# Attention in double steps: four shift matmuls together, row scores and values in turn

**Profiler page.** One profiled execution on the slowest core, in us unless ns is written; L12 is line 12 of the kernel. 1 busy time (PEld: TensorE's weight loads), 2 busy tenths in 40 slices (PEclk: granted clock), 3 DMA queues, 4 the chain that ended last, 5 costly groups with the idle time before them and its releaser, 6 DMA issues.

```text
span 2887.1 us, 52280 instructions; the slowest of 8 cores (2868.5 to 2887.1 us)
## 1 busy us (share of the span) xinstructions
PE 2776.9 (96%) x19122; PEld 1526.4 (53%) x19122; DVE 1356.3 (47%) x2325; ACT 1038.3 (36%) x1550; POOL 337.2 (12%) x294
## 2 busy tenths in 40 slices
PE   4999999999999999999998998999999899999999
PEld 3644455555555555544444445555464555646776
DVE  4655877677777777754444611212121121212555
ACT  3555566666666666661112011111111111111000
POOL 3200000000000000012231100001000010101211
PEclk8999999999999999999999999999999999999999
DMA  9999999986546546443568959677795978758996
GB/s 265 153 117 120 119 148 110 111 100 111 91 86 118 110 96 118 80 97 140 189 201 268 322 196 323 244 290 249 253 314 225 314 253 286 261 222 293 329 316 241
DMA packets 77524, 569.01 MB, mean 197 GB/s; under 512 B 32592, under 2 KB 32864, under 8 KB 45152
## 3 DMA queue, kind: packets, MB, share of 16 engines
q0 software_dynamic: 31920, 420.81, 62.0%
q1 hardware_dynamic: 45360, 144.85, 14.0%
HBM read 600.37 MB, written 210.76 MB: 281 GB/s over the span
## 4 chain that ended last, share of the span: by engine, by line
PE 88%; DMA 5%; DVE 2%; issue 2%; ACT 1%; POOL 0%; DVEq 0%; ACTq 0%; POOLq 0%; SPq 0%
PE pp L1347 18%; PE pb L1280 10%; PE pp L1251 9%; PE pb L1347 9%; PE pb L1304 8%; PE pp L1328 8%; PE pp L1147 8%; PE pp L1268 6%; PE pp L1151 6%; PE pb L1251 4%; DMA w1b<-s_w,widx 3%; DMA xin<-x 2%; PE pp L1116 1%; DMA w1b<-s_w 1%; PE pp L1358 1%
## 5 line engine op out<-in xcount | busy, mean ns | idle before, releaser
L720 DVE TENSOR_REDUCE mx<-pb 128x1 f32<-128x512 f32 x1024 | 659.4, 686 | 259.2 <-PE pb L1280 258.5
L985 ACT ACTIVATE et<-pp 128x1024 bf16<-128x1024 f32 x512 | 524.0, 1023 | 313.7 <-PE pp L1151 302.3
L1304 PE MATMUL pb<-kv,et 128*128 128x129 bf16 x4096 | 326.9, 222 | 9.7 <-ACT raw L981 4.7
L1304 PEld LDWEIGHTS pb<-kv,et 128*128 128x128 bf16 x4096 | 274.1, 98 | 97.2 <-issue 23.0
L1280 PE MATMUL pb<-kv,q 128*128 128x512 bf16 x1024 | 314.2, 387 | 3.2 <-DVE mx L720 2.8
L1147 PE MATMUL pp<-q,kv 128*128 128x512 bf16 x1024 | 307.5, 382 | 6.6 <-issue 4.2
L1251 PE MATMUL pp<-w2b,h 128*128 128x512 bf16 x1312 | 294.6, 382 | 3.5 <-DMA w2b<-s_w,widx 2.0
L1347 PE MATMUL pp<-xtb,w3b 128*128 128x256 bf16 (+2 forms) x1920 | 282.6, 308 | 2.7 <-issue 2.7
L1347 PE MATMUL pp<-xtb,w1b 128*128 128x512 bf16 (+2 forms) x1760 | 270.8, 315 | 12.1 <-DMA w1b<-s_w,widx 10.8
L1328 PE MATMUL pp<-xnt,wsl 128*128 128x512 bf16 x1152 | 253.0, 380 | 0.7 <-DMA wsl<-wkp 0.7
L1347 PEld LDWEIGHTS pp<-xtb,w3b 128*128 128x128 bf16 x1920 | 178.2, 98 | 101.1 <-issue 2.8
(11 more groups left out here) (226 smaller groups left out, 2419.9 us busy)
## 6 DMA issues: line engine op xcount, KB each, us to landing
s_out<-base SPq DMA_DIRECT2D x43, 1024.0 KB, 10.3
s_w<-w1p POOLq DMA_DIRECT2D x9, 4096.0 KB, 32.2
s_w<-w3p POOLq DMA_DIRECT2D x9, 4096.0 KB, 31.3
s_w<-w2p POOLq DMA_DIRECT2D x9, 4096.0 KB, 29.3
xin<-x SPq DMA_DIRECT2D x16, 1024.0 KB, 27.9
xres<-x SPq DMA_DIRECT2D x16, 1024.0 KB, 7.9
s_xmid<-xres SPq DMA_DIRECT2D x16, 1024.0 KB, 3.8
y<-base SPq DMA_DIRECT2D x16, 1024.0 KB, 10.8
```

What stands on the lines that cost most here:

```text
L720: ve.tensor_reduce(R.mx[n // 16 % 2][:, n % 16:n % 16 + 1], R.pb[4 + n % 2][:, 0:512], AX.X, ALU.max).then_inc(S.v_max, 1)
L985: sc.activation(R.et[u % 2][:, st * 1024:(st + 1) * 1024], R.pp[st % 2][:, :], AF.Exp, scale=1.0 / HD).then_inc(S.a_e, 1)
L1304: mm = te.matmul(R.pb[6][:, 0:VW], R.et[u % 2][:, kc * 512 + qt * 128:kc * 512 + (qt + 1) * 128], R.vtm[:, g, kc, :], start=(kc == 0), sto ...
```

**Old kernel.**

- time, median of 3 runs: 2894.48 us (2892.7 to 3181.13)
- the profiled execution: 2888.11 us, span 2887.1 us on its slowest core
- spans of the 8 cores: 2868.5 to 2887.1 us
- TensorE matmul / weight load busy: 2776.9 us (96%) / 1526.4 us (53%)
- VectorE / ScalarE busy: 1356.3 us (47%) / 1038.3 us (36%)
- chain that ended last: TensorE 88%, DMA 5%, VectorE 2%
- row scores (L1280), 1024 matmuls: 314.2 us busy, 3.2 us idle before them
- row maxima (L720), 1024: 659.4 us busy, 686 ns each, 259.2 us idle before them
- TensorE busy and granted clock, 1000 to 1200 us: 199.87 of 200 us, 1.00

**Computes.**

```python
scores = jnp.einsum('bqhd,bkhd->bhqk', q, k_exp) * hd ** (-0.5)
attn = jax.nn.softmax(scores, axis=-1)
out = jnp.einsum('bhqk,bkhd->bqhd', attn, v_exp).reshape(b, s, d)
return out @ wo + bo
```

**Modification.** The 8 steps of a unit become 4 double steps. In each, TensorE runs the two key score matmuls of the even step (they open its two banks), the two shift matmuls that close them, two shift matmuls that open the banks of the odd step, and the two key score matmuls that close those. The four shift matmuls read four groups of 32 rows (before: two groups, used in every step), so VectorE now fills all four column groups of `mt`. Then the four row score matmuls and the sixteen value matmuls follow in turns of one and four. The first value matmuls of a unit wait for half of its exponentials instead of all.

```diff
--- before.py
+++ after.py
@@ -724,7 +724,7 @@
 def shift_cols(ve, own, R, S, u, part):
 
     cols = R.mt[u % 2][:].rearrange("p (j r w) -> p j r w", j=4, r=4)
-    nm = R.nm[:].unsqueeze(2).broadcast_to([128, 4, 2])
+    nm = R.nm[:].unsqueeze(2).broadcast_to([128, 4, 4])
     if part == 0:
         ve.wait_ge(S.v_max, 16 * (u + 1))
         ge(ve, S.v_mt, u)
@@ -733,10 +733,10 @@
     elif part == 1:
         own.wait()
         ge(ve, S.p_mt, u - 1)
-        own.mark(ve.tensor_copy(cols[:, :, 0:2, 0], nm))
+        own.mark(ve.tensor_copy(cols[:, :, :, 0], nm))
     else:
         own.wait()
-        ve.tensor_tensor(cols[:, :, 0:2, 1], nm, cols[:, :, 0:2, 0], ALU.subtract).then_inc(S.v_mt, 1)
+        ve.tensor_tensor(cols[:, :, :, 1], nm, cols[:, :, :, 0], ALU.subtract).then_inc(S.v_mt, 1)
 
 
 def rope(ve, own, R, S, m):
@@ -1130,45 +1130,45 @@
 
     te.wait_ge(S.v_v, 16)
     turn_shift(te, R, S, 0)
-    for u in range(UNITS + 2):
+    for u in range(UNITS):
+        g = u // 4 // (H // G)
+        for k in range(4):
+            a, b = 2 * k, 2 * k + 1
+            if u == 0 and k == 0:
+                te.wait_ge(S.a_ev, NKQ - 2)
+            if k == 0:
+                te.wait_ge(S.a_sh, u + 1)
+            ge(te, S.a_e, 8 * u + a - 1)
+            key_scores(te, R, u, g, a, start=True, stop=False)
+            add_shift(te, R, u, a, start=False, stop=True).then_inc(S.p_s, 1)
+            if u == 0 and k == 0:
+                te.wait_ge(S.a_ev, NKQ)
+            ge(te, S.a_e, 8 * u + b - 1)
+            add_shift(te, R, u, b, start=True, stop=False)
+            key_scores(te, R, u, g, b, start=False, stop=True).then_inc(S.p_s, 1)
+            if k == 2 and u + 1 < UNITS:
+                turn_shift(te, R, S, u + 1)
+            if k == 3 and u >= 2:
+                turn_normed(te, R, S, u)
+            if k == 0 and u + 2 < UNITS:
+                te.wait_ge(S.v_out, 8 + 4 * ((u + 2) // 4 + 1))
+            for i in range(4):
+                if u + 2 < UNITS:
+                    score_rows(te, R, S, 16 * (u + 2) + 4 * k + i)
+                if u > 0:
+                    values(te, R, S, u - 1, k, i)
+    for u in range(UNITS, UNITS + 2):
         if u == UNITS:
             te.wait_ge(S.a_ao, UNITS - 3)
             te.wait_ge(S.wo_ld, 16)
-        g = u // 4 // (H // G)
-        for st in range(8):
-            if u < UNITS:
-                if u == 0 and st < 2:
-                    te.wait_ge(S.a_ev, NKQ - 2 + 2 * st)
-                if st == 0:
-                    te.wait_ge(S.a_sh, u + 1)
-                ge(te, S.a_e, 8 * u + st - 1)
-                for i in range(2):
-                    kc = 2 * st + i
-                    te.matmul(R.pp[st % 2][:, i * 512:(i + 1) * 512],
-                              R.kt[g][:, kc * 128:(kc + 1) * 128],
-                              R.q[:, u * 512:(u + 1) * 512], start=True, stop=False)
-                for i in range(2):
-                    mm = te.matmul(R.pp[st % 2][:, i * 512:(i + 1) * 512], R.onesb[32 * i:32 * i + 32, :],
-                                   R.sh[u % 2][32 * i:32 * i + 32, :], start=False, stop=True)
-                mm.then_inc(S.p_s, 1)
-            if u + 2 < UNITS:
-                if st == 0:
-                    te.wait_ge(S.v_out, 8 + 4 * ((u + 2) // 4 + 1))
-                for n in range(16 * (u + 2) + 2 * st, 16 * (u + 2) + 2 * st + 2):
-                    score_rows(te, R, S, n)
-            if 1 <= u <= UNITS:
-                values(te, R, S, u - 1, st)
-            if u == UNITS and st in (1, 3, 5) or u == UNITS + 1 and st == 0:
-                out_proj(te, R, S, 0, st // 2 if u == UNITS else 3)
-            if st == 4 and u + 1 < UNITS:
-                turn_shift(te, R, S, u + 1)
-            if st == 6 and u >= 2:
-                te.wait_ge(S.q_nm, u - 1)
-                te.wait_ge(S.a_sh, min(u + 2, UNITS))
+        for k in range(4):
+            if u == UNITS:
                 for i in range(4):
-                    mm = te.transpose(R.pb[7][:, :].bitcast(BF16)[:, 512 + i * 128:640 + i * 128],
-                                      R.aon[u % 2][:, i * 128:(i + 1) * 128], R.idb[:])
-                mm.then_inc(S.p_ao, 1)
+                    values(te, R, S, u - 1, k, i)
+            if u == UNITS and k < 3 or u == UNITS + 1 and k == 0:
+                out_proj(te, R, S, 0, k if u == UNITS else 3)
+            if k == 3:
+                turn_normed(te, R, S, u)
 
     te.wait_ge(S.rc_ld, 32)
     te.wait_ge(S.gw_ld, 16)
@@ -1292,19 +1292,47 @@
     mm.then_inc(S.p_mt, 1)
 
 
-def values(te, R, S, u, st):
-
-    qt, half = divmod(st, 2)
+def key_scores(te, R, u, g, st, start, stop):
+
+    for i in range(2):
+        kc = 2 * st + i
+        mm = te.matmul(R.pp[st % 2][:, i * 512:(i + 1) * 512], R.kt[g][:, kc * 128:(kc + 1) * 128],
+                       R.q[:, u * 512:(u + 1) * 512], start=start, stop=stop)
+    return mm
+
+
+def add_shift(te, R, u, st, start, stop):
+
+    for i in range(2):
+        r = 32 * (2 * (st % 2) + i)
+        mm = te.matmul(R.pp[st % 2][:, i * 512:(i + 1) * 512], R.onesb[r:r + 32, :],
+                       R.sh[u % 2][r:r + 32, :], start=start, stop=stop)
+    return mm
+
+
+def turn_normed(te, R, S, u):
+
+    te.wait_ge(S.q_nm, u - 1)
+    te.wait_ge(S.a_sh, min(u + 2, UNITS))
+    for i in range(4):
+        mm = te.transpose(R.pb[7][:, :].bitcast(BF16)[:, 512 + i * 128:640 + i * 128],
+                          R.aon[u % 2][:, i * 128:(i + 1) * 128], R.idb[:])
+    mm.then_inc(S.p_ao, 1)
+
+
+def values(te, R, S, u, qt, part):
+
     a = 4 * u + qt
     g = u // 4 // (H // G)
-    if half == 0:
+    if part == 0:
         ge(te, S.a_raw, a)
-        te.wait_ge(S.a_e, 8 * u + 8)
-    for kc in range(8 * half, 8 * half + 8):
+    if part % 2 == 0:
+        te.wait_ge(S.a_e, 8 * u + (4 if qt == 0 and part == 0 else 8))
+    for kc in range(4 * part, 4 * part + 4):
         mm = te.matmul(R.pb[6][:, 0:VW],
                        R.et[u % 2][:, kc * 512 + qt * 128:kc * 512 + (qt + 1) * 128],
                        R.vtm[:, g, kc, :], start=(kc == 0), stop=(kc == 15))
-    if half == 1:
+    if part == 3:
         mm.then_inc(S.p_av, 1)
 
 
```

**Outcome.** Change in run time: +0.67%.

The ratio of the changed kernel to the kernel before is 1.0067, 95% interval [1.0047, 1.0087]: slower by 0.7%, about 19 us. Its undisturbed runs took 2910.8 to 2917.4 us, against 2892.7 to 2894.5 us. (In some runs of both kernels the cores of one die had a lower clock, and the median over all runs of the changed kernel, 3213.86 us, lies among these; they are left out of the ratio.)

A forecast was written before the change was run, and what follows sets the result against it. TensorE, never still in attention, was taken to set the pace, now waiting for row maxima: double steps of 3.59 against 3.52 us, +17 us over 248, less 3 us in the last two units, giving 2908 us, range 2882 to 2942.

The forecast's parts named there:

- The four shift matmuls share the array: Attention, TensorE: a double step loses one shift stretch, 0.32 us and about 0.08 more, falling bare from 3.52 to about 3.12 us.
- Scores 2 and 3 wait for maxima 0 and 1: Row score burst on two banks: score 3 comes at 1.85 us after score 0 instead of 1.35, so TensorE stands 0.5 us.
- the release: Before score 3, after maximum 1 ends: semaphore and weight load, estimated at about 0.07 us.
- the sum: Double step in attention: 1.29 (keys and shifts) + 1.85 + 0.45 = 3.59 us, against 3.52.
- In sum +17 us over 248 double steps: Attention units with row scores, 62 x 4 double steps: 3.59 us each against 3.52 adds 17 us.
- less 3 us in the last two units: Last two attention units, without row scores: 8 double steps x 0.4 give back 3 us.
- ScalarE doesn't bind: Attention: ScalarE has two exponentials of 1.02 us and small copies in 3.6 us, so it sets no limit.
- The way to the other side: Maxima release banks earlier or burst hides: 256 x 0.4 = 102 us won, 2792 us; chance 0.14 for over 2% faster.

**Why the prediction was right.**

The forecast was 2908 us, a small loss; the undisturbed runs took 2911 to 2917 us, and the ratio is 1.0067 [1.0047, 1.0087]. The main cause of the outcome is a wait that the new order of TensorE's work makes: four row score matmuls come in one burst, have two banks, and each bank is free only when VectorE has taken the maximum. Each double step loses 0.57 us there, more than the 0.4 us that it gains from the four shift matmuls in one pass. Three runs show it. With the maxima shortened to 128 of 512 columns and nothing else changed, the scores stood 0.46 us apart and the undisturbed unit fell from 15.11 to 12.92 us (ratio 0.9796). The same shortening in the kernel before left its unit at 14.55 us (0.9963). With all work kept and only the four scores moved apart in TensorE's order, the unit was 12.87 us (0.9803).

Point by point:

- The four shift matmuls share the array, and without a wait the double step falls from 3.52 to about 3.12 us: right. The four started within 0.01 us of each other, keys and shifts took 1.30 us (predicted 1.29), and with the maxima shortened the double step was 3.12 us. With the second pair put back on the first pair's row groups, each double step took 0.21 us more, 53 us in all. The Trainium skill, "TensorE: Matmul & The Clock Gate", section "The mechanism", says that matmuls in different row groups of the array overlap and start about 4 ns apart; the traces agree, with 0.33 us to the next group of matmuls for four row groups and 0.54 us for two used twice.
- Scores 2 and 3 wait for maxima 0 and 1, and TensorE stands 0.5 us a double step: right in mechanism; the stand is 0.57 us. The mis-sized term is the release, from the end of a maximum to the start of the next score: taken as 0.07 us, an estimate that no row gave, measured 0.15 us (maximum 1 ended at 1003.74 + 1.29 = 1005.03, score 3 began at 1005.18). So the double step was 3.67 us and not 3.59, and its loss against the two steps of 3.52 us was 0.15 us, twice the 0.07 that the sum has.
- In sum +17 us over 248 double steps, less 3 us in the last two units: the total is near, partly by luck. The unit grew by 0.56 us, and 62 x 0.56 = 35 us, twice the 17. Two errors went the other way: the last four units gave back 4.6 us and not 3, and what 59 units took beyond their even pace, which I had not counted, fell from 15.5 to 9.9 us. A TensorE with waits has room to absorb such disturbances, which is likely but was not tested by itself.
- ScalarE doesn't bind: right; before its exponentials it was idle for 138.4 us until the shift matmuls, while TensorE waited for it for 2.3 us in all before the key scores.
- The way to the other side, 2792 us with the whole gain of 102 us, was the bare gain carried to the total. Where the wait was taken away, the kernel gained 2.0% over the kernel before and not 3.5%. At an even pace 59 units would have gained 59 x 1.68 = 99 us; they gained 44 (873.9 to 830.1 us). The other 55 us went into gaps of 1 to 4.5 us in which TensorE waited for nothing shown, and into the lower clock behind them. These gaps come with the weight conversions that run beside attention: with the conversions issued later, four of eight cores ran 59 units in 761 to 765 us, and the kernel before in 860 instead of 874 us. What TensorE lacks in them is most likely its next instructions: with the scores apart, 155 of the 168 gaps of over 1 us ended 0.8 to 1.6 us after an instruction packet had landed, which comes only every 13 us. Why the transfers make these packets late is not shown.

**What to carry to other kernels.**

When matmuls are regrouped, write down for each bank the time from one use to the next, and compare it with what the reader of the bank needs: the lag to its start, its duration and the release (here 0.48 + 0.68 + 0.15 = 1.31 us for the first score of a burst, where two turns gave only 0.90). A grouping that saves TensorE time can be kept if the matmuls with a reader behind them are then spread over the step; here that turned 0.7% slower into 2.0% faster than the kernel before. And expect a denser stage to keep only part of its gain where transfers fill the DMA engines.

**What the runs showed of the hardware.**

- The release of a bank from VectorE to TensorE took 0.15 to 0.16 us (end of a maximum to start of the matmul), twice my estimate.
- Transfers that TensorE doesn't wait for still stop it: with the scores apart and a DMA share of 1.0 in many stretches it stood for 50 us in 880 us on one core without a wait that the profile shows, the longest time 3.5 us; with no transfers beside it, 2.1 us on the slowest of the four cores that kept their clock. Of 168 such gaps of over 1 us 155 ended 0.8 to 1.6 us after a 16 KB packet on an instruction queue had landed, in the kernel before 34 of 35.
- Behind such a gap, in which TensorE stood for 3.2 us, the granted clock was 0.51 (from 521.7 to 525.0 us), though TensorE was busy again; so a gap can cost more than its own length. Stretches at 0.5 sum to 36 us a core between 360 and 1240 us with the scores apart, and to 5 us in the kernel before.
- In one execution without such gaps, four of eight cores fell from a granted clock of 1.00 to 0.81 while TensorE was fully busy, one die's cores 4 and 5 together at 671 us and cores 2 and 3 of the other together at 838 us, and stayed there for the rest of attention; a unit then took 15.14 instead of 12.87 us. Cores 0, 1, 6 and 7 stayed at 1.00, and so did all cores of the kernel before with its 14.55 us units, in its one execution. Why these four fell is not shown. The Trainium skill, "TensorE: Matmul & The Clock Gate", section "Seeing it yourself", describes a peak-current limiter that takes a whole die to 13/16 of the clock once three of its cores run dense matmuls. The level agrees, 0.81; the scope doesn't: all eight cores ran this load, only two of each die fell, and the two dies 167 us apart.
